# A fused attention and expert kernel: two transposes, one turn of score maxima and one cast put elsewhere in hand-written engine orders

## The chip, the cores and the metric

The kernel runs on all 8 cores of one Trainium2 chip. Each core works on 4 of the 32 sequences, with no traffic between cores. The metric is the device time in microseconds (us) of the slowest core. Line numbers such as L1143 are those of the kernel before.

## The reference

A block of cross-attention and a mixture of experts, both added to the residual x and scaled by a tanh of a gate:

```python
x = x + jnp.tanh(g_xattn[0]) * attention(_layernorm(x), ctx_1024, ctx_1024, mask, Wq, bq, Wk, bk, Wv, bv, Wo, bo)   # 16 heads of 8
x = x + jnp.tanh(g_ffn[0]) * experts(_layernorm(x), Wm, bm, expert_emb, W1, b1, W2, b2, Wo, bo)

# experts: 8 heads of 16 per token, 16 experts of 64 hidden, the two best are taken
h = x @ Wm + bm
t = h.reshape(bs * L_ * H, HD)
w = jax.nn.softmax(t @ expert_emb, axis=-1)
topw, topi = jax.lax.top_k(w, K)
hmid = jax.nn.gelu(jnp.einsum('td,edi->tei', t, W1) + b1, approximate=False)
eo = jnp.einsum('tei,eio->teo', hmid, W2) + b2
comb = (jnp.take_along_axis(eo, topi[:, :, None], axis=1) * topw[:, :, None]).sum(axis=1)
return comb.reshape(bs, L_, d) @ Wo + bo
```

The sizes: x and context are 32 x 128 x 128, float32, with a padding mask over the keys.

## The kernel before

A core's 4 sequences make 2 halves of 2 sequences (N = 256 tokens). Each engine has one instruction list written out by hand; semaphores (`wait_ge`, `then_inc`) are the only order between engines, so an engine that waits holds up everything behind it in its list.

**Attention.** For each sequence b, TensorE makes 4 peak products (L946, L967) in the two banks `peak_bank`; VectorE takes their maxima into `m_sb` (L456). `max_turn(b)` (L985) transposes the maxima into `turn_bank`, VectorE's `shift(b)` (L461) makes the shifts of them, and TensorE adds these to the scores (`score_masks`, `scores` L1008, `shifted` L1018). ScalarE takes the exponentials (`exps`, L799); `values_sum` and `weights_sum` (both L1027) make the numerator and the denominator, which VectorE divides (`denominator` L499, `attended` L504). `attn_out(g)` (L1050) projects a half; `residual` (L509) gives x2, whose layer norm is `xn` (`ln2`, L446; the reciprocal root is GpSimd's, L289).

**From x2 to h.** `x2_turn(g)` (L921 by way of `halves_turn`) transposes xn into `turn_bank`, ScalarE copies it to `x2T` (L863, L881), `h_proj(g)` (L1066) multiplies by Wm into `mix_bank` or `turn_bank`. ScalarE's `h_split` writes h twice with its bias: rounded to bf16 (`h_part[.., 0, ..]`, L783, semaphore `h_high`) and in float32 (`hT`, L836, `h_full`). The rest is split into two more bf16 parts: h_left (L492), its cast (L494) and the low part (L487), by VectorE for g = 0 and by GpSimd for g = 1 (L347 to L351). SyncE stores the parts to DRAM and loads them back as the stacked operand `h_stk`; the first 4 units' operand is made on the core by `first_stacks` (L1118) and `ahead_copy` (L617).

**Experts.** 32 units n, 16 for each half: `first_product(n)` (L1143) into banks 0 to 3, ScalarE's Gelu into `hid` (L893), and for each 2 units one `second_product(k)` (L1160), which is issued 2 units behind. `first_product(n)` waits for Gelu n - 2. `behind(n)` puts other work between the units: it is called after `first_product(n)` and ahead of the second product of an odd n.

**Gates.** `logits(g)` (L1074) go to VectorE: best (L529), lg_sh (L534), tie (L540, two float32 operands in SBUF), top, hot, lg, the second best in the same way, and for g = 1 an exponential out of tanh (ScalarE's `gates_tanh` L871, `gate_root` L576, `gate_over` L582, `gate_rise` L588). GpSimd makes the shares and their parts (L384 to L398). `gates_turn(g)` (L1088) transposes them, `gates_copy(g)` (L621) copies them, and `repeat_gates(k)` (L1107) spreads them over the rows of output k; `gated_held(k)` (L632) multiplies on VectorE. `repeat_gates(0)` waits until VectorE has read the second logits (`lg2_ready`), and `repeat_gates(3)` until `gated_held(1)` is done, because they share two banks.

## Time and profile before

| | us |
|---|---|
| median of 3 runs (lowest, highest) | 93.86 (93.74, 94.02) |
| the profiled execution's own time | 93.58 |
| its span, slowest core (all cores 91.4 to 92.0) | 92.0 |
| outside the span | 1.58 |
| TensorE busy | 82.6 (90%) |
| VectorE busy | 61.5 (67%) |
| ScalarE busy | 60.9 (66%) |
| GpSimd busy | 39.2 (43%) |

Times in the trace are counted from the span's start on core 0, the slowest. PE is TensorE's matmuls, PEld its weight loads, DVE VectorE, ACT ScalarE, POOL GpSimd, SP SyncE. Rows of a timeline that stand for several instructions can overlap their neighbours, since the engines are pipelined; the ends of matmuls are modelled.

### The profile page before, as it was taken

How to read it: one execution, taken by the hardware profiler on the slowest of the kernel's cores; microseconds unless marked ns; L12 is line 12 of the kernel's file. 1: busy time of each engine (PE TensorE's matmuls, PEld its weight loads, DVE VectorE, ACT ScalarE, POOL GpSimd, SP SyncE). 2: the span in 40 equal slices, each digit the busy share in tenths (PEclk: the TensorE clock that was granted, in tenths of full speed). 3: DMA queues.
4: the chain of work that ended last, by engine and by line, in shares of the span. 5: the costliest groups of instructions: out<-in, count | busy, mean ns of one | idle time of the engine just before them, and what ended most of it. 6: DMA issues, size and time to landing. Idle time of an engine off the chain costs nothing.

```text
span 92.0 us, 2296 instructions; the slowest of 8 cores (91.4 to 92.0 us)
## 1 busy us (share of the span) xinstructions
PE 82.6 (90%) x710; PEld 35.5 (39%) x710; DVE 61.5 (67%) x137; ACT 60.9 (66%) x88; POOL 39.2 (43%) x54
## 2 busy tenths in 40 slices
PE   3996989997999999998999499999999999998970
PEld 1344523422856325636433123233323532334560
DVE  1049589475395898267688736999995765587840
ACT  3344893594990170197998499999988979795210
POOL 6930621129899102000000328703568999753200
PEclk9999999999999999999999999999999999999999
DMA  2999991000000000022400002223000000000012
GB/s 10 240 186 285 344 307 65 0 0 7 4 11 7 0 0 0 7 86 86 128 7 0 0 0 89 89 85 86 0 0 7 0 0 0 0 4 7 0 43 71
DMA packets 4801, 5.20 MB, mean 57 GB/s; under 512 B 326, under 2 KB 4022, under 8 KB 4662
## 3 DMA queue, kind: packets, MB, share of 16 engines
q1 hardware_dynamic: 4646, 4.85, 19.3%
q10 hardware_dynamic: 144, 0.21, 0.6%
q8 instruction: 6, 0.10, 0.4%
q14 instruction: 5, 0.04, 0.1%
HBM read 3.98 MB, written 1.05 MB: 55 GB/s over the span
## 4 chain that ended last, share of the span: by engine, by line
PE 61%; DVE 13%; issue 10%; ACT 5%; DMA 4%; POOL 2%; DVEq 1%; ACTq 0%; POOLq 0%
PE psum L1160 12%; PE psum L946 9%; PE psum L1143 8%; PE psum L1027 6%; PE psum L1008 5%; DMA x_sb<-x 4%; PE psum L967 4%; PE psum L1107 3%; PE psum L1176 2%; PE psum L921 2%; POOL rs L289 2%; ACT hid L893 2%; PE psum L1066 1%; PE psum L1050 1%; ACT L875 1%
## 5 line engine op out<-in xcount | busy, mean ns | idle before, releaser
L893 ACT ACTIVATE hid<-psum 128x1024 f32<-128x1024 f32 x32 | 31.1, 1024 | 2.2 <-PE psum L1143 2.2
L1143 PE MATMUL psum<-h_stk,w_stk 128*128 128x512 bf16 x64 | 18.4, 381 | 0.2 <-ACT hid L893 0.2
L1160 PE MATMUL psum<-hid,sb_e 128*32 128x512 f32 x128 | 17.0, 603 | 0.0
L289 POOL TENSOR_TENSOR rs<-ve,minus_half 128x2 f32<-128x2 f32 x4 | 3.0, 738 | 23.7 <-DVE ve L441 23.7
L456 DVE TENSOR_REDUCE m_sb<-psum 128x4 f32<-128x512 f32 x16 | 10.5, 686 | 2.9 <-PE psum L967 2.9
L799 ACT ACTIVATE prob<-psum 128x1024 f32<-128x1024 f32 x8 | 7.8, 1023 | 5.5 <-PE psum L1018 5.5
L377 POOL TENSOR_TENSOR w_rep<-w_rep 128x512 f32<-128x512 f32 x7 | 8.8, 1277 | 3.3 <-DVE w_rep L650 2.3
L1143 PEld LDWEIGHTS psum<-h_stk,w_stk 128*128 128x128 bf16 x64 | 4.7, 97 | 13.8 <-issue 12.7
L499 DVE RECIPROCAL rden<-psum 128x128 f32<-128x128 f32 x4 | 3.8, 958 | 4.0 <-PE psum L1027 4.0
L946 PE MATMUL psum<-mask_qb,identb 128*128 128x512 bf16 x16 | 6.1, 381 | 0.4 <-DVE m_sb L456 0.3
L632 DVE TENSOR_TENSOR w_rep<-psum,prob 128x512 f32<-128x512 f32 x8 | 5.3, 677 | 1.1 <-PE psum L1107 1.1
L967 PE MATMUL psum<-k_diag,q_quads 128*128 128x512 bf16 x16 | 5.9, 380 | 0.0
L1107 PE MATMUL psum<-gT,repb 128*128 128x256 bf16 x32 | 5.4, 272 | 0.5 <-DVE w_rep L638 0.3
L909 PE MATMUL psum<-warm 128*128 128x512 bf16 x8 | 3.6, 625 | 1.6 <-DVE warm L659 1.6
L946 PE MATMUL psum<-mask_kb,identb 128*128 128x512 bf16 x16 | 4.6, 378 | 0.3
L1160 PEld LDWEIGHTS psum<-hid,sb_e 128*32 128x32 f32 x128 | 2.7, 108 | 5.0 <-issue 4.8
L1008 PE MATMUL psum<-q_diag,k_full 32*128 32x512 f32 x32 | 4.6, 640 | 0.0
L1107 PEld LDWEIGHTS psum<-gT,repb 128*128 128x128 bf16 x32 | 3.0, 97 | 3.9 <-issue 1.8
L632 DVE TENSOR_TENSOR w_rep<-psum,v_blk 128x512 f32<-128x512 f32 x4 | 2.7, 689 | 2.6 <-PE psum L1107 2.6
L461 DVE TENSOR_TENSOR shifts<-psum,sb_a 128x512 bf16<-128x512 f32 x4 | 2.8, 690 | 2.4 <-PE psum L985 2.4
L1027 PE MATMUL psum<-prob,v_blk 128*32 128x128 f32 x128 | 4.3, 276 | 0.0
L1027 PE MATMUL psum<-prob,sb_d 128*32 128x128 f32 x128 | 4.3, 275 | 0.0
(144 smaller groups left out, 141.9 us busy)
## 6 DMA issues: line engine op xcount, KB each, us to landing
sb_e<-pack_e SPq DMA_DIRECT2D x1, 1032.0 KB, 10.9
w_raw<-w SPq DMA_DIRECT2D x1, 512.0 KB, 8.9
sb_d<-pack_d SPq DMA_DIRECT2D x1, 384.0 KB, 7.2
h_scr<-h_part SPq DMA_DIRECT2D x2, 192.0 KB, 2.4
h_stk<-h_scr SPq DMA_DIRECT2D x1, 384.0 KB, 4.3
h_stk<-h_scr SPq DMA_DIRECT2D x1, 288.0 KB, 3.3
mask_qi<-mask_q SPq DMA_DIRECT2D x1, 256.0 KB, 5.3
sb_c<-pack_c SPq DMA_DIRECT2D x1, 256.0 KB, 6.0
```

Of the source, the lines that this page charges most:

```text
L377: nc.gpsimd.tensor_tensor(z[:, g, 0, f, :], z[:, g, 0, f, :], z[:, g, 1, f, :], ALU.add).then_inc(z_sum, 1)
L456: nc.vector.reduce_max(m_sb[:, b, i, 0:IN_QUAD], peak_bank[k % 2].rearrange("p (j n) -> p j n", n=S), AXX).then_inc(m_ready, 1)
L632: nc.vector.tensor_tensor(gate_rows(z, k).rearrange("p f n -> p (f n)"), rep_bank(k)[:, :], held(k), ALU.mult).then_inc(rep_read, 1)
L799: nc.scalar.activation(prob[:, b % PROB_BUFS, 2 * h:2 * h + 2, :].rearrange("p i n -> p (i n)"), psum[:, 2 * h:2 * h + 2, :].rearrange("p ...
L893: nc.scalar.activation(hid[:, n % HID_BUFS, :], psum[:, slot:slot + 2, :].rearrange("p k n -> p (k n)"), ACT.Gelu).then_inc(hid_sb, 1)
L946: mm(dst[:, :], identb[:, :], mask_tile[:, b, :].unsqueeze(1).broadcast_to([P, IN_QUAD, S]), start=True, stop=False, skip_group_check=True)
L967: mm(peak_bank[k % 2], q_quads[:, g, i, first:first + S], k_diag[:, b, :, :].rearrange("p j n -> p (j n)"), start=False, stop=True, skip_g ...
L1008: mm(score_bank[i], k_full[rows, g, first:first + S], q_diag[rows, b, :, :].rearrange("p j n -> p (j n)"), start=False, stop=False, skip_g ...
L1027: last = mm(dst[c * 32:(c + 1) * 32, :], factor(c, j), prob[:, b % PROB_BUFS, c, j * S:(j + 1) * S], start=(j == 0), stop=(j == IN_QUAD - 1))
L1107: last = mm(rep_bank(k)[:, odd * N:(odd + 1) * N], repb[:, first:first + P], gT[:, g, pair, :], start=True, stop=True)
L1143: last = mm(bank[2 * (n % 2) + k], w1_stk[:, tile * P:(tile + 1) * P], h_stk[:, g, pair, :].rearrange("p f n -> p (f n)"), start=True, sto ...
L1160: last = mm(y_bank[k % 2][t * 32:(t + 1) * 32, :], at["w2"][:, tile * 32:(tile + 1) * 32], hid[:, slot, t % 2 * 2 * N:(t % 2 + 1) * 2 * N] ...
```

## The change

Seven edits, all of them of order or place:

- TensorE: `max_turn(1)` ahead of `scores(1)`; `x2_turn(0)` writes `peak_bank[1]`, stands with `h_proj(0)` ahead of `scores(3)`, and waits for the last maxima in place of the last shift; the 3 matmuls of `keep_warm(3)`, whose results nobody reads, are gone.
- TensorE, experts: `x2_turn(1)` from behind `first_product(6)` to behind `second_product(2)`, which is the third; `h_proj(1)` from unit 7 to unit 8; `logits(1)` from behind `first_product(8)` to behind `second_product(3)`.
- ScalarE: the copy of `x2T`, `h_split(1)` and `gates_tanh(1)` one unit later each; for g = 0 the bf16 write of h is left out.
- VectorE: that bf16 write becomes a cast out of `hT` (new L493) for g = 0; `attended(2)` ahead of `h_parts(0)`; `gates_copy(0)` ahead of `peak_logit(1, 2)`.

```diff
--- before.py
+++ after.py
@@ -489,6 +489,9 @@
             def h_parts(g):
 
                 dve.wait_ge(h_full, g + 1)
+                if g == 0:
+                    nc.vector.tensor_copy(h_part[:, g, 0, :], hT[:, g, :]).then_inc(h_high, 1)
+                dve.wait_ge(h_high, g + 1)
                 nc.vector.tensor_tensor(h_left[:, g, :], hT[:, g, :], h_part[:, g, 0, :], ALU.subtract).then_inc(h_rest, 1)
                 dve.wait_ge(h_rest, g + 1)
                 nc.vector.tensor_copy(h_part[:, g, 1, :], h_left[:, g, :]).then_inc(h_mid, 1)
@@ -703,10 +706,10 @@
             ln2(0)
             shift(3)
             denominator(2)
+            attended(2)
             h_parts(0)
             low(0, h_part, h_left, h_mid, h_low)
             peak_logit(0, 1)
-            attended(2)
             logits_shift(0)
             ahead_copy()
             best_ranks(0)
@@ -736,8 +739,8 @@
             gate_root(1)
             chosen(1, 1)
             leave_out(1)
+            gates_copy(0)
             peak_logit(1, 2)
-            gates_copy(0)
             second_ties(1)
             gate_over(1)
             gated_held(0)
@@ -830,10 +833,14 @@
                     nc.scalar.activation(q_diag[:, g * SEQ:(g + 1) * SEQ, j, :], q_full[:, g, :].rearrange("p (b n) -> p b n", n=S),
                                          ACT.Copy, scale=col(C_HEAD + j)).then_inc(q_diag_ready[g], 1)
 
+            def h_full_copy(g, source):
+
+                with_bias(g, hT[:, g, :], source, h_ps, C_BM, h_full)
+
             def h_split(g, source):
 
                 with_bias(g, h_part[:, g, 0, :], source, h_ps, C_BM, h_high)
-                nc.scalar.activation(hT[:, g, :], source[:, 0:N], ACT.Identity, bias=col(C_BM)).then_inc(h_full, 1)
+                h_full_copy(g, source)
 
             keys_high(0)
             keys(0)
@@ -860,8 +867,8 @@
             exps(2, 0)
             exps(2, 1)
             act.wait_ge(x2T_ps, 1)
-            nc.scalar.copy(x2T[:, 0, :], turn_bank[:, 0:N]).then_inc(x2T_sb, 1)
-            h_split(0, mix_bank)
+            nc.scalar.copy(x2T[:, 0, :], peak_bank[1][:, 0:N]).then_inc(x2T_sb, 1)
+            h_full_copy(0, mix_bank)
             exps(3, 0)
             exps(3, 1)
 
@@ -876,12 +883,12 @@
 
             def behind(n):
 
-                if n == 6:
+                if n == 7:
                     act.wait_ge(x2T_ps, 2)
                     nc.scalar.copy(x2T[:, 1, :], turn_bank[:, 0:N]).then_inc(x2T_sb, 1)
-                if n == 7:
+                if n == 8:
                     h_split(1, turn_bank)
-                if n == 10:
+                if n == 11:
                     gates_tanh(1)
 
             for n in range(HALVES * UNITS):
@@ -1054,10 +1061,10 @@
                 pe.wait_ge(x2n_ready, g + 1)
                 pe.wait_ge(x2_ready, g + 1)
                 if g == 0:
-                    pe.wait_ge(shifts_ready, SEQS)
+                    pe.wait_ge(m_ready, QUADS * SEQS)
                 else:
                     pe.wait_ge(lg2_ready, 1)
-                halves_turn(g, x2n, turn_bank, x2T_ps)
+                halves_turn(g, x2n, (peak_bank[1], turn_bank)[g], x2T_ps)
 
             def h_proj(g):
                 pe.wait_ge(x2T_sb, g + 1)
@@ -1236,8 +1243,8 @@
             score_masks(1, 0)
             peak_mask(2, 0)
             score_masks(1, 1)
+            max_turn(1)
             scores(1)
-            max_turn(1)
             peak_product(2, 0)
             peak_mask(2, 1)
             shifted(1)
@@ -1268,12 +1275,11 @@
             score_masks(3, 1)
             values_sum(2)
             max_turn(3)
-            scores(3)
             x2_turn(0)
             weights_sum(2)
             h_proj(0)
+            scores(3)
             shifted(3)
-            keep_warm(3)
             logits(0)
             keep_warm(2)
             first_stacks()
@@ -1284,12 +1290,8 @@
 
             def behind(n):
 
-                if n == 6:
-                    x2_turn(1)
-                if n == 7:
+                if n == 8:
                     h_proj(1)
-                if n == 8:
-                    logits(1)
                 if n in GATES_AT:
                     gates_turn(GATES_AT.index(n))
                 for k in REP_AT.get(n, ()):
@@ -1307,6 +1309,10 @@
                     second_product((n - Y_LAG) // 2)
                 if n == 3:
                     attn_out(1)
+                if n == 7:
+                    x2_turn(1)
+                if n == 9:
+                    logits(1)
             sum_experts(1, (0, 1))
             project_first()
             project_last()
```

In TensorE's list, the turn of the second sequence's maxima (`max_turn(1)`, L985, L992 after) stands against the scores (L1008, L1015 after). Before:

```order
L946 MATMUL psum<-mask_qb,identb 128x512
L946 MATMUL psum<-mask_kb,identb 128x512 x2
L1008 MATMUL psum<-q_diag,k_full 128x512 x4
L985 MATMUL psum<-sb_b,m_sb 128x128
L967 MATMUL psum<-k_diag,q_quads 128x512
L946 MATMUL psum<-mask_qb,identb 128x512
L1018 MATMUL psum<-shifts,ones 128x512 x4
```

And after:

```order
L953 MATMUL psum<-mask_qb,identb 128x512
L953 MATMUL psum<-mask_kb,identb 128x512 x2
L992 MATMUL psum<-sb_b,m_sb 128x128
L1015 MATMUL psum<-q_diag,k_full 128x512 x4
L974 MATMUL psum<-k_diag,q_quads 128x512
L953 MATMUL psum<-mask_qb,identb 128x512
L1025 MATMUL psum<-shifts,ones 128x512 x4
```

Between the turn and the matmuls with its shifts there are now the 4 score matmuls too.

In TensorE's list from the last `max_turn` to the first logits: L921 (L928 after) is `x2_turn(0)`, L1066 (L1073) `h_proj(0)`, L1008 (L1015) `scores(3)`. Before:

```order
L985 MATMUL psum<-sb_b,m_sb 128x128
L1008 MATMUL psum<-q_diag,k_full 128x512 x4
L921 MATMUL psum<-sb_b,xn 128x128 x2
L1027 MATMUL psum<-prob,sb_d 32x128 x16
L1066 MATMUL psum<-xT,sb_d 128x256
L1018 MATMUL psum<-shifts,ones 128x512 x4
L977 MATMUL psum<-warm 128x512 x3
L1074 MATMUL psum<-sb_e,hT 128x128 x2
L977 MATMUL psum<-warm 128x512 x2
```

And after:

```order
L992 MATMUL psum<-sb_b,m_sb 128x128
L928 MATMUL psum<-sb_b,xn 128x128 x2
L1034 MATMUL psum<-prob,sb_d 32x128 x16
L1073 MATMUL psum<-xT,sb_d 128x256
L1015 MATMUL psum<-q_diag,k_full 128x512 x4
L1025 MATMUL psum<-shifts,ones 128x512 x4
L1081 MATMUL psum<-sb_e,hT 128x128 x2
L984 MATMUL psum<-warm 128x512 x2
```

The scores have moved behind `h_proj(0)`, and three warm matmuls are gone.

In TensorE's list around the second x2, units 6 to 9: L1143 (L1150 after) is the first product, L1160 (L1167) the second, L1074 (L1081) the logits. Before:

```order
L1143 MATMUL psum<-h_stk,w_stk 128x512 x2
L921 MATMUL psum<-sb_b,xn 128x128 x2
L1143 MATMUL psum<-h_stk,w_stk 128x512 x2
L1066 MATMUL psum<-xT,sb_d 128x256
L1160 MATMUL psum<-hid,sb_e 32x512 x4
L1143 MATMUL psum<-h_stk,w_stk 128x512 x2
L1074 MATMUL psum<-sb_e,hT 128x128 x2
L1143 MATMUL psum<-h_stk,w_stk 128x512 x2
L1160 MATMUL psum<-hid,sb_e 32x512 x4
```

And after:

```order
L1150 MATMUL psum<-h_stk,w_stk 128x512 x4
L1167 MATMUL psum<-hid,sb_e 32x512 x4
L928 MATMUL psum<-sb_b,xn 128x128 x2
L1150 MATMUL psum<-h_stk,w_stk 128x512 x2
L1073 MATMUL psum<-xT,sb_d 128x256
L1150 MATMUL psum<-h_stk,w_stk 128x512 x2
L1167 MATMUL psum<-hid,sb_e 32x512 x4
L1081 MATMUL psum<-sb_e,hT 128x128 x2
```

Unit 7 and the third second product now stand ahead of the transposes, and unit 9 and the fourth second product ahead of the logits.

## Rows read from the trace of the kernel before

**Rows 1.** The profile page, its first line.

```profile
span 92.0 us, 2296 instructions; the slowest of 8 cores (91.4 to 92.0 us)
```

**Rows 2.** TensorE's waits: who waited <- for whom: us, times, longest.

```profile
PE psum L921 <- DVE xn L446: 1.9, 2, 1.4
...
PE psum L1018 <- DVE shifts L461: 0.5, 1, 0.5
```

**Rows 3.** The expert stage: stretch, length, busy us (instructions) by engine, clock.

```profile
55.00:84.00 29.00, 28.48 (x200) 10.00 (x200) 22.81 (x39) 26.89 (x31) 18.75 (x25) 1.00 0.10 29
```

**Rows 4.** Timeline, first two sequences: start, us, engine, line, operation [idle before].

```profile
20.14 1.14 PE L1008 MATMUL psum<-q_diag,k_full 32*128 32x512 f32 x8
...
21.21 0.33 PE L985 MATMUL psum<-sb_b,m_sb 128*128 128x128 f32 x1
...
21.64 0.69 DVE L461 TENSOR_TENSOR shifts<-psum,sb_a 128x512 bf16<-128x512 f32 x1 [1.62 <-PE psum L985]
...
22.48 0.40 PE L1018 MATMUL psum<-shifts,ones 32*128 32x512 bf16 x4 [0.51 <-DVE shifts L461]
```

**Rows 5.** Timeline, the first x2 to the first logits' shift.

```profile
35.26 0.59 DVE L446 TENSOR_SCALAR xn<-x,mv,rs 128x128 f32<-128x128 f32 x2
...
36.90 0.44 PE L921 MATMUL psum<-sb_b,xn 128*128 128x128 f32 x2
...
38.28 0.70 PE L1066 MATMUL psum<-xT,sb_d 128*128 128x256 f32 x2
...
38.49 0.96 DVE L499 RECIPROCAL rden<-psum 128x128 f32<-128x128 f32 x1 [1.79 <-PE psum L1027]
...
39.45 0.47 ACT L836 ACTIVATE hT<-psum,sb_a 128x256 f32<-128x256 f32 x1
...
40.02 0.43 DVE L492 TENSOR_TENSOR h_left<-hT,h_part 128x256 f32<-128x256 f32 x1 [0.57 <-ACT hT L836]
...
40.55 0.29 DVE L494 CAST h_part<-h_left 128x256 bf16<-128x256 f32 x1
...
41.82 0.42 DVE L534 TENSOR_TENSOR lg_sh<-psum,best 128x256 f32<-128x256 f32 x1
```

**Rows 6.** Timeline, the engines around the second x2.

```profile
49.10 1.94 ACT L893 ACTIVATE hid<-psum 128x1024 f32<-128x1024 f32 x2 [0.34 <-PE psum L1143]
...
51.41 0.60 DVE L446 TENSOR_SCALAR xn<-x,mv,rs 128x128 f32<-128x128 f32 x2 [0.65 <-POOL rs L289]
...
52.37 0.41 PE L921 MATMUL psum<-sb_b,xn 128*128 128x128 f32 x2 [1.38 <-DVE xn L446]
...
52.87 0.37 ACT L881 COPY xT<-psum 128x256 f32<-128x256 f32 x1 [1.25 <-PE psum L921]
...
53.14 1.03 ACT L893 ACTIVATE hid<-psum 128x1024 f32<-128x1024 f32 x1
...
53.38 0.67 PE L1066 MATMUL psum<-xT,sb_d 128*128 128x256 f32 x2 [0.18 <-ACT xT L881]
```

**Rows 7.** The chain that ended last, behind them: start, us, what.

```profile
54.05 0.99 PE psum L1160 x8
...
55.05 0.54 PE psum L1143 x2
...
55.59 0.46 PE psum L1074 x4
```

**Rows 8.** Timeline, VectorE's and GpSimd's work for the gates.

```profile
43.34 0.41 DVE L540 SCALAR_TENSOR_TENSOR tie<-lg_sh,sb_e 128x256 f32<-128x256 f32 x1
...
56.50 0.42 DVE L529 TENSOR_REDUCE best<-psum 128x16 f32<-128x256 f32 x1 [0.56 <-PE psum L1074]
...
57.54 0.67 POOL L394 TENSOR_TENSOR share_left<-share,parts 128x256 f32<-128x256 f32 x1
...
57.56 0.93 DVE L540 SCALAR_TENSOR_TENSOR tie<-lg_sh,sb_e 128x256 f32<-128x256 f32 x1
...
65.80 0.38 PE L1107 MATMUL psum<-gT,repb 128*128 128x256 bf16 x2 [0.20 <-DVE w_rep L632]
```

## The prediction

> **What bounds the kernel now.** I read the page first: the span is 92.0 us [rows 1], the execution's own time 93.58, so 1.58 lie around it, and the median of the runs is 93.86, 0.28 above this execution. All sums below are differences, taken off 93.58 and carried to the median unchanged. Then the stages: from 55 to 84 us TensorE is busy 28.48 of 29.0 us at a granted clock of 1.00, the upper of its two levels (2.4 GHz), ScalarE 26.9 [rows 3]. So in the expert units a microsecond is won only if TensorE gets there earlier. Then TensorE's waits: it stood 0.51 us for the second sequence's shifts [rows 2, 4] and 1.38 us for the second half's normalised x2 [rows 2, 6]. Last the chain that ended last and the timeline: from the second logits on, VectorE works nearly without a break until the gated output that frees a bank for TensorE's repeat at 65.80, where TensorE had waited 0.20 us [rows 8]. Behind that point TensorE is full. So there are three places to cost: the 0.51 at 22 us, the path from x2 to the first logits at 36 to 42 us, and the stretch from the second x2 to the repeat at 65.80. All times below are those of before; a gain at one place is carried as a shift of all that lies behind it.
>
> **The early turn (A).** Now the scores of sequence 1 start at 20.14, the turn of the maxima at 21.21, VectorE's shifts start at 21.64 after 1.62 us of idleness, and the matmuls that need them start at 22.48, 1.27 after the turn [rows 4]. VectorE was idle from 20.02, so the maxima are complete by then, and the turn can start at about 20.2. The shifts are then usable at 20.2 + 1.27 = 21.5. TensorE's own work between is unchanged in sum, so it arrives at 22.48 - 0.51 = 21.97, with the shifts waiting. The wait goes whole: **0.51**, 0.50 taken. The order behind waits on the maxima of the next sequence, whose products now come 0.27 later against the turn but 0.24 to 0.5 earlier by the clock of the trace, since the stall stood just behind them. No load from outside fixes a time behind it, so the half microsecond travels. If the stall only moves on to another wait it is worth nothing: bounds 0 to 0.51.
>
> **From x2 to the first gates (B).** Now xn ends at 35.26 + 0.59 = 35.85, but the transposes start at 36.90 behind the scores [rows 5]. At the second x2 the same pair shows the plain latency: xn ends at 52.01, the transposes start at 52.37, 0.36 [rows 6]. So the new start is 35.85 + 0.36 = 36.21, **0.69 earlier**. The bank is another one because the old still holds the maxima that the shifts read. `h_proj(0)` started 1.38 after the transposes with the denominator's matmuls between; that stays, so it starts 0.69 earlier, at 37.59. hT ended at 39.92, as the second of two passes of ScalarE; it is the only one now, so it ends at 39.92 - 0.69 = 39.23 less most of a pass of 0.47, about 38.85 [rows 5].
>
> VectorE has another order. The reciprocal starts 0.69 earlier, at 37.80, and ends at 38.76. `attended(2)` follows it; it needs the reciprocal's result, which costs about 0.17, and 0.28 for itself: 39.2. It was hidden behind the split before, between the best and lg_sh (gap 0.1), so now it is on the path. Then the new cast: no row has it, but the cast of h_left has the same size and types, 0.29 [rows 5], and 0.1 for its own semaphore. It starts at 39.13 (consecutive operations overlap by 0.08), so h_left starts at 39.13 + 0.29 + 0.10 = 39.52 instead of 40.02. From there to lg_sh nothing on the path changes, 1.80 us: lg_sh at 41.32 instead of 41.82, **0.50 earlier** [rows 5]. The bounds: if the cast is hidden wholly the gain is 0.69, and if `attended` and the cast cost what they take one after the other with full latencies it is 0.40. The logits come in time: TensorE has scores and shifts after the projection, 37.59 + 0.70 + 1.14 + 0.40 less overlap [rows 4, 5], so logits from about 39.7, and VectorE wants them at 40.8. The last sequence's two exponentials have the size of two Gelus, 1.94 [rows 6]: 41.7 at the latest, just ahead of the gates' exponential, which comes behind lg_sh. The 3 warm matmuls filled a wait for hT; gone they give nothing by themselves, because `first_stacks` still waits for the low part. Through lg_sh, the exponential and the table load the first Gelu moves the same 0.50, and so does TensorE's first unit. A + B: the units start 1.0 earlier.
>
> **The second x2 and the logits (C).** Here I count in B's shift only (-0.50); A moves before and after alike. The Gelu pair of units 4 and 5 ends at 51.04 [rows 6], now 50.54. `first_product(7)` needs it: 50.54 + 0.14 (as x2T's copy ends at 53.24 and h_proj starts at 53.38) = 50.68. Unit 7 takes 0.54 and the second product 0.99 [rows 7], to 52.21. The normalised x2 allowed the transposes at 52.37 - 0.50 = 51.87, so **the wait of 1.38 is filled** with 1.53 of work, and the turn starts at 52.21. Now ScalarE pays: its copy starts 0.50 after the turn (52.37 to 52.87), and Gelu 7 stands behind it, 0.27 after the copy's start, 1.03 long [rows 6]: 52.21 + 0.50 + 0.27 + 1.03 = 54.01. `first_product(9)` waits for it, 54.15, then 0.54 + 0.99: the logits start at 55.68. Before they started at 55.59 [rows 7]. So **the logits come 0.09 later** relative to B's gain of 0.50. What is queued behind the logits on VectorE is the whole of the second gates. hT for them is there at 52.21 + 0.50 + 0.51 + 1.64 = 54.86; the 1.64 is the first half's way from h_proj to hT [rows 5].
>
> From the logits to the repeat at 65.80 VectorE is the limit. Two stretches of it are longer than their work [rows 7, 8]. Best starts at 56.50, 0.45 after the logits' modelled end (55.59 + 0.46 = 56.05), against about 0.1 at other handovers (the turn at 21.21 + 0.33, the shifts at 21.64 [rows 4]). And tie takes 0.93 where the first half's took 0.41 [rows 8]; it started at 57.56 together with GpSimd's subtraction at 57.54. After, best starts at 56.59 and tie at 57.65, while GpSimd's chain, which goes by the shares and B, runs 0.50 early: its subtraction is at 57.04 to 57.71. They overlap by 0.06 instead of all of it, so I take the **0.52** as gone: the repeat at 65.80 + 0.09 - 0.52 = 65.37, a gain of 0.43. The Trainium skill speaks against that: "GPSIMD Engine Reference", section "1. Specifications", has GpSimd sharing SBUF interfaces with VectorE, with contention for instructions with two SBUF inputs. Our 0.93 against 0.41 agrees. By that rule GpSimd's next operation, a cast, would still slow tie, and the gain would be -0.09 instead of 0.43; that is rival 1 below.
>
> The 0.35 before best I leave, since no row explains it. Bounds of C: loss of 0.09 with both, and at the top TensorE's own arrival. It was there at 65.60, and 1.53 of its work (unit 9 and the fourth second product) now lies ahead of the logits: by work alone 65.60 + 0.09 - 1.53 = 64.16. On the way it waits for GpSimd's parts and for VectorE's reading of the second logits, whose chains are 0.50 early at most, so I take half of these 1.64, 0.8, as the top: B and C together are worth -0.09 to 0.8, taken at **0.43**.
>
> **Edits costed at nothing.** The swap of `gates_copy(0)` and the second best: VectorE does both one after the other either way; the copy needs the gate transposes, which TensorE makes ahead of unit 13; were they late, the second best would wait with the copy and pay the lateness in full. `gates_tanh(1)` a unit later: VectorE wants its result only behind tie, top and an output's copy, which cover it; without them it would cost a Gelu's 1.03 at most. The second h's store and load go by GpSimd's low part, 0.50 early, while unit 16 comes at most 0.8 early: if they had no slack at all, that would show as 0.3 in rival 2 and nothing in the forecast.
>
> **Sum.** A 0.50 + (B and C) 0.43 = 0.93. The execution: 93.58 - 0.93 = 92.65; the median: 93.86 - 0.93 = **92.93**.
>
> **The rivals.**
> Rival 1, tie stays slow or another 0.5 of VectorE's chain appears: C gives -0.09, total 0.41, 93.45. For it: GpSimd has work at that time in either case. Against: the slow one lay exactly on a two-operand subtraction. Chance 0.22.
> Rival 2, VectorE's chain loses both the 0.52 and the wait of 0.35 before best, and TensorE is the limit: total 0.5 + 0.8 = 1.3, 92.55. For it: what VectorE did right before best is now long done. Against: if best starts earlier, tie falls on the subtraction again. Chance 0.15.
> Rival 3, the early turn does nothing (the stall goes to the next maxima or exponentials): total 0.43, 93.43. Against: ScalarE and VectorE both stood idle there. Chance 0.08.
> Rival 4, slower: the late logits. Counted from `first_product(6)` the logits now come 0.59 later (0.09 + 0.50), because Gelu 7 stands behind a copy that stands behind the second product. What pays for it is what comes ahead, A + B = 1.0. If less than 0.31 of that arrives, with tie as slow as before, the kernel is more than 0.28 slower; with nothing of it, 0.59: 94.45. For it: ScalarE is idle about 0.6 us before that copy in the new order, a new wait. Against: A and B rest on plain waits. Chance 0.06; between 0.31 and 0.87 arriving, no change: 0.09.
> My forecast 0.40.
>
> **How the numbers follow.** 0.3% of 93.86 is 0.28 us, about what a measurement of this kernel can tell from no change. The likeliest case has its own range from the bounds of B (0.40 to 0.69) and a few tenths at C: 92.65 to 93.25. For 8 in 10 rivals 1 to 3 are taken in: 92.45 to 93.6. Faster: 0.40 + 0.22 + 0.15 + 0.08 = 0.85, less some of rivals 1 and 3, which lie only 0.13 beyond the bound: 0.80. Within 0.3%: 0.09 and 0.05 of these, 0.14. Slower 0.06.
>
> **What would show it.** In the profile after: no wait of TensorE for shifts at 22 us; the first x2's transposes about 1.2 us earlier than 36.90 and the first Gelu about 1.0 earlier; the wait of 1.38 gone, with about 0.6 us of ScalarE's idleness ahead of the second x2T copy; the logits' start near 55.68 - 0.50 = 55.2; tie near 0.41; the repeat that stood at 65.80 near 64.9, with TensorE waiting some 0.3 for it. Wrong would make me: a new wait behind the early turn, tie still at 0.9, or GpSimd's parts or the load holding TensorE.

## The result, and the profile after

| | before | after |
|---|---|---|
| median, 4 runs each | 93.87 us (93.74 to 94.02) | 92.61 us (92.48 to 92.88) |
| ratio, 95% interval | | 0.9869 (0.9841 to 0.9898) |
| profiled execution | 93.58 | 92.48 |

The kernel is 1.2 to 1.3 us faster; the interval is 0.96 to 1.49 us. The forecast, 92.93, is 0.32 above the median, inside its range of 92.45 to 93.6. Three executions of the experiments below (94.53 us of B alone, 95.01 with GpSimd's subtraction held, 94.94 of the kernel before) fell in a slower state of the chip and are left out of the ratios.

The page of the kernel after, whose slowest core is now core 7:

```profile
span 90.9 us, 2292 instructions; the slowest of 8 cores (90.4 to 90.9 us)
```

The expert stage of the same execution, the columns as in [rows 3]:

```profile
55.00:84.00 29.00, 27.99 (x202) 9.85 (x200) 21.90 (x39) 25.45 (x30) 18.60 (x25) 1.00 0.10 29
```

In these 29 us TensorE now has a microsecond without work (27.99 busy, 28.48 before), at the same clock of 1.00. It comes to the stage earlier and then waits more. TensorE's waits from 50 to 66 us say for whom:

```profile
PE psum L1150 <- ACT hid L900: 0.4, 2, 0.3
...
PE psum L1095 <- POOL parts L398: 0.4, 1, 0.4
...
PE psum L1114 <- DVE w_rep L635: 0.4, 1, 0.4
```

The 1.38 us for the normalised x2 [rows 2, 6] are gone. In their place stand 0.4 for Gelus, 0.4 for GpSimd's parts and 0.4 for VectorE's gated output, where the last was 0.2 before.

Cores start their loads at slightly different moments, so I compare by a mark inside the kernel: the matmuls that add the shifts of sequence 1 (22.48 in [rows 4], 22.17 after). Counted from there the repeat stands at the same time within 0.04 us on all 8 cores, before and after.

**The early turn.** One row of before that was not shown, the last key masks ahead of the scores:

```profile
19.61 0.59 PE L946 MATMUL psum<-mask_kb,identb 128*128 128x512 bf16 x2
```

And after, the timeline of the same place:

```profile
19.93 0.59 PE L953 MATMUL psum<-mask_kb,identb 128*128 128x512 bf16 x2
...
20.36 0.27 PE L992 MATMUL psum<-sb_b,m_sb 128*128 128x128 f32 x1
...
20.56 1.14 PE L1015 MATMUL psum<-q_diag,k_full 32*128 32x512 f32 x8
...
20.74 0.69 DVE L461 TENSOR_TENSOR shifts<-psum,sb_a 128x512 bf16<-128x512 f32 x1 [0.39 <-PE psum L992]
...
22.17 0.40 PE L1025 MATMUL psum<-shifts,ones 32*128 32x512 bf16 x4
```

From those masks to the shifts' matmuls it was 22.48 - 19.61 = 2.87 us, now 22.17 - 19.93 = 2.24: 0.63 won. The row at 22.17 names no wait. VectorE's shifts (20.74) run beside the scores (20.56).

**From x2 to the first gates.** The rows that answer to [rows 5]:

```profile
34.94 0.59 DVE L446 TENSOR_SCALAR xn<-x,mv,rs 128x128 f32<-128x128 f32 x2
...
35.89 0.41 PE L928 MATMUL psum<-sb_b,xn 128*128 128x128 f32 x2 [0.31 <-DVE xn L446]
...
37.45 0.96 DVE L502 RECIPROCAL rden<-psum 128x128 f32<-128x128 f32 x1 [1.07 <-PE psum L1034]
...
38.58 0.29 DVE L507 TENSOR_TENSOR attnT<-psum,rden 128x128 f32<-128x128 f32 x1 [0.17 <-DVE rden L502]
...
38.79 0.28 DVE L493 CAST h_part<-hT 128x256 bf16<-128x256 f32 x1
...
39.18 0.43 DVE L495 TENSOR_TENSOR h_left<-hT,h_part 128x256 f32<-128x256 f32 x1
...
40.97 0.42 DVE L537 TENSOR_TENSOR lg_sh<-psum,best 128x256 f32<-128x256 f32 x1
```

The transposes start 0.36 after xn (35.89 against 34.94 + 0.59), as at the second x2 before. From the mark to lg_sh it was 41.82 - 22.48 = 19.34, now 40.97 - 22.17 = 18.80: 0.54 won. `attended(2)` at 38.58 and the new cast at 38.79 are on the path, as foreseen, between the reciprocal and h_left.

**The second x2 and the logits.** The rows that answer to [rows 6]:

```profile
48.28 1.94 ACT L900 ACTIVATE hid<-psum 128x1024 f32<-128x1024 f32 x2 [0.34 <-PE psum L1150]
...
51.88 0.44 PE L928 MATMUL psum<-sb_b,xn 128*128 128x128 f32 x2
...
52.41 0.37 ACT L888 COPY xT<-psum 128x256 f32<-128x256 f32 x1 [0.70 <-PE psum L928]
...
52.67 1.03 ACT L900 ACTIVATE hid<-psum 128x1024 f32<-128x1024 f32 x1
...
55.37 0.71 PE L1081 MATMUL psum<-sb_e,hT 128*128 128x128 f32 x4
```

And the chain's row of the logits, which answers to the last of [rows 7]:

```profile
55.44 0.64 PE psum L1081 x4
```

The logits with their weight loads (PEld), before and after:

```profile
55.21 0.63 PEld L1074 LDWEIGHTS psum<-sb_e,hT 128*128 128x128 f32 x4
...
55.42 0.61 PE L1074 MATMUL psum<-sb_e,hT 128*128 128x128 f32 x4
```

```profile
55.37 0.52 PEld L1081 LDWEIGHTS psum<-sb_e,hT 128*128 128x128 f32 x4 [0.84 <-issue]
```

The turn has no wait any more. ScalarE's copy starts 0.53 behind it and the Gelu 0.26 behind that. From the mark the logits' row started at 55.42 - 22.48 = 32.94, and now at 55.37 - 22.17 = 33.20: 0.26 later. They also last longer, 0.71 in the timeline where it was 0.61, so they end 0.36 later. Before, their weight loads began 0.21 ahead of them; now they begin together.

**The gates.** VectorE, GpSimd and the repeat, answering to [rows 8]:

```profile
56.19 0.42 DVE L532 TENSOR_REDUCE best<-psum 128x16 f32<-128x256 f32 x1 [2.21 <-PE psum L1081]
...
56.72 0.67 POOL L394 TENSOR_TENSOR share_left<-share,parts 128x256 f32<-128x256 f32 x1
...
57.24 0.43 DVE L543 SCALAR_TENSOR_TENSOR tie<-lg_sh,sb_e 128x256 f32<-128x256 f32 x1
...
64.97 0.38 PE L1114 MATMUL psum<-gT,repb 128*128 128x256 bf16 x2 [0.36 <-DVE w_rep L635]
```

Best starts 0.11 behind the logits' end (55.37 + 0.71), where it was 0.47 (56.50 against 55.42 + 0.61), so from the mark it stands where it stood: 34.02 both times. Tie takes 0.43 and not 0.93. The repeat is at 64.97 - 22.17 = 42.80 from the mark, against 65.80 - 22.48 = 43.32: 0.52 won. TensorE waits 0.4 us for it.

### The profile page after: what moved, and what is told of

Read it like the earlier page. It is cut to its first block, busy times and chain, and to the rows that moved or that the text cites. A ratio compares the mean times of both kernels' runs of the same rounds, so it can differ in the third digit from the quotient of the medians.

```text
span 90.9 us, 2292 instructions; the slowest of 8 cores (90.4 to 90.9 us)
## 1 busy us (share of the span) xinstructions
PE 81.3 (89%) x707; PEld 34.5 (38%) x707; DVE 61.4 (68%) x138; ACT 60.6 (67%) x87; POOL 39.4 (43%) x54
## 4 chain that ended last, share of the span: by engine, by line
PE 62%; DVE 10%; issue 10%; ACT 8%; DMA 4%; POOL 2%; DVEq 1%; ACTq 0%; POOLq 0%
PE psum L1167 13%; PE psum L1150 10%; PE psum L953 9%; PE psum L1034 7%; ACT hid L900 5%; PE psum L974 4%; DMA x_sb<-x 4%; PE psum L1015 4%; PE psum L1114 3%; PE psum L1183 2%; PE psum L928 2%; PE psum L1057 1%; ACT L882 1%; PE psum L940 1%; PE psum L1025 1%
## 5 line engine op out<-in xcount | busy, mean ns | idle before, releaser
L1150 PE MATMUL psum<-h_stk,w_stk 128*128 128x512 bf16 x64 | 18.5, 381 | 0.6 <-ACT hid L900 0.6
L1167 PE MATMUL psum<-hid,sb_e 128*32 128x512 f32 x128 | 17.0, 604 | 0.0
L1150 PEld LDWEIGHTS psum<-h_stk,w_stk 128*128 128x128 bf16 x64 | 4.8, 97 | 13.3 <-issue 12.3
L1167 PEld LDWEIGHTS psum<-hid,sb_e 128*32 128x32 f32 x128 | 2.6, 108 | 5.1 <-issue 4.9
L1015 PE MATMUL psum<-q_diag,k_full 32*128 32x512 f32 x32 | 4.6, 640 | 0.0
L823 ACT ACTIVATE q_quads<-psum,sb_a 32x256 bf16<-32x256 f32 x8 | 3.7, 464 | 0.7 <-PE psum L940 0.5
```

The source lines that it names most:

```text
L1015: mm(score_bank[i], k_full[rows, g, first:first + S], q_diag[rows, b, :, :].rearrange("p j n -> p (j n)"), start=False, stop=False, skip_g ...
L1150: last = mm(bank[2 * (n % 2) + k], w1_stk[:, tile * P:(tile + 1) * P], h_stk[:, g, pair, :].rearrange("p f n -> p (f n)"), start=True, sto ...
L1167: last = mm(y_bank[k % 2][t * 32:(t + 1) * 32, :], at["w2"][:, tile * 32:(tile + 1) * 32], hid[:, slot, t % 2 * 2 * N:(t % 2 + 1) * 2 * N] ...
```

## The experiments

All ratios are to the kernel before on the same chip; the changed kernel's is that of the result. "Repeat" is the time from the mark to the third wait for the repeat's bank (65.80 before), "logits" that to the second half's logits, both on core 3 of each trace, except before (core 0) and the changed kernel (core 7); "best" and "tie" are VectorE's operations for them.

| kernel | ratio (95%) | logits | best | tie takes | repeat |
|---|---|---|---|---|---|
| before | 1 | 32.94 | 34.02 | 0.93 | 43.32 |
| changed | 0.9869 (0.9841 to 0.9898) | 33.20 | 34.02 | 0.43 | 42.80 |
| A alone | 0.9931 (0.9913 to 0.9949) | 32.93 | 34.01 | 0.93 | 43.30 |
| changed without A | 0.9926 (0.9908 to 0.9943) | 33.20 | 34.02 | 0.43 | 42.82 |
| B alone | 0.9922 (0.9906 to 0.9938) | 32.44 | 33.24 | 0.61 | 42.68 |
| C alone | 1.0059 (1.0042 to 1.0076) | 33.69 | 34.88 | 0.59 | 43.83 |
| A and B | 0.9850 (0.9823 to 0.9876) | 32.43 | 33.24 | 0.59 | 42.66 |
| logits and turn a place earlier | 0.9875 (0.9851 to 0.9898) | 32.59 | 33.38 | 0.43 | 42.87 |
| the same, tanh earlier | 0.9870 (0.9840 to 0.9900) | 32.60 | 33.38 | 0.42 | 42.89 |
| 8 satisfied waits ahead on VectorE | 1.0004 (0.9981 to 1.0028) | 32.95 | 33.66 | 0.69 | 43.19 |
| GpSimd's subtraction held | 1.0024 (1.0007 to 1.0041) | 32.96 | 34.04 | 0.42 | 43.59 |
| changed, logits earlier | 0.9855 (0.9826 to 0.9885) | 32.60 | 33.39 | 0.42 | 42.87 |
| changed, warm matmuls back | 0.9865 (0.9832 to 0.9897) | 33.21 | 34.02 | 0.43 | 42.81 |
| changed, gates copy back | 0.9862 (0.9830 to 0.9894) | 33.21 | 34.02 | 0.45 | 42.83 |

**The early turn alone, and the changed kernel without it.**

```diff
-            scores(1)
             max_turn(1)
+            scores(1)
```

> Before, with only the early turn (max_turn(1) ahead of scores(1)). Theory (plain shift): the 0.5 us wait for the shifts of sequence 1 is gone and all behind it, the second logits and the repeat at 65.80 too, is 0.5 to 0.65 us earlier: ratio about 0.994. VectorE's 0.35 before best and the 0.93 of tie stay. Rival (the stall moves on): another wait of TensorE between 23 and 36 us takes it back, ratio 0.998 or more.

> The changed kernel with the turn of sequence 1 put back behind its scores. Theory (plain shift): 0.5 to 0.65 us slower than the changed kernel, ratio to the kernel before about 0.993. Rival (A was worth nothing): ratio as the changed kernel, 0.987.

Measured: 0.9931 alone, 0.65 us. In the changed kernel it is worth the difference of 0.9869 and 0.9926, 0.53 us with the two intervals' width about it; from the mark its rows are those of the changed kernel within 0.02 us. The theory of the plain shift holds: behind the mark the trace of A alone is that of before within 0.02 us, best and tie included. The rival, a stall that moves on, falls.

**The first half's edits alone (B).**

```diff
-            scores(3)
             x2_turn(0)
             weights_sum(2)
             h_proj(0)
+            scores(3)
             shifted(3)
-            keep_warm(3)
```

With the other bank, VectorE's cast of the high part and `attended(2)` ahead of it, as in the change.

> Before, with only the first half's edits: the first x2's transposes and projection ahead of the last scores in another bank, the cast of the high part on VectorE, attended(2) earlier, three warm matmuls gone. Theory: first_stacks and the first Gelu 0.5 earlier, the second logits and the repeat 0.5 earlier, ratio about 0.995, since GpSimd's subtraction moves along and tie stays at 0.93. If the short wait before best (0.35) goes with the position of VectorE's instructions, it is gone here too, since two instructions more stand ahead of it. Rival (the gain is swallowed by a wait for the exponentials or the table load): ratio 0.998 or more.

Measured: 0.9922, 0.73 us. The logits come 0.50 earlier, as expected, but the repeat 0.64, and tie does not stay at 0.93, which the theory had. The logits' row and the row of best, core 3:

```profile
54.69 0.61 PE L1077 MATMUL psum<-sb_e,hT 128*128 128x128 f32 x4
...
55.49 0.41 DVE L532 TENSOR_REDUCE best<-psum 128x16 f32<-128x256 f32 x1
```

Best starts 0.19 behind the logits' end, against 0.47 before, and VectorE is busy with an output's copy (54.82, 0.75 long) until then. So the wait is shorter by 0.28; in the changed kernel, where VectorE is free, all of 0.36 is gone. Tie falls to 0.61.

**The expert units' edits alone (C).**

```diff
-                if n == 6:
-                    x2_turn(1)
-                if n == 7:
+                if n == 8:
                     h_proj(1)
-                if n == 8:
-                    logits(1)
...
+                if n == 7:
+                    x2_turn(1)
+                if n == 9:
+                    logits(1)
```

With ScalarE's and VectorE's orders as in the change.

> Before, with only the expert units' edits (second x2 turned behind the third second product, projection, logits, ScalarE's copy, split and tanh later, gates_copy(0) ahead of the second best). Theory (VectorE's gate chain sets the end): TensorE's wait of 1.38 us is gone, but the logits start 0.6 to 0.7 later than 55.59; tie falls to about 0.42 because GpSimd's subtraction is past, and the 0.35 before best goes: the repeat at 65.80 is 0.2 to 0.3 earlier, ratio 0.997. Rival (TensorE sets the end, so its filled wait is won): the repeat a microsecond earlier, ratio 0.990 or less. Rival (late logits cost in full): 0.6 slower, ratio 1.006.

Measured: 1.0059, **0.55 us slower**. The mark, the logits, best, tie and the repeat, core 3:

```profile
22.36 0.40 PE L1018 MATMUL psum<-shifts,ones 32*128 32x512 bf16 x4 [0.51 <-DVE shifts L461]
...
56.05 0.71 PE L1074 MATMUL psum<-sb_e,hT 128*128 128x128 f32 x4
...
57.24 0.42 DVE L529 TENSOR_REDUCE best<-psum 128x16 f32<-128x256 f32 x1 [2.72 <-PE psum L1074]
...
58.30 0.59 DVE L540 SCALAR_TENSOR_TENSOR tie<-lg_sh,sb_e 128x256 f32<-128x256 f32 x1
...
66.19 0.38 PE L1107 MATMUL psum<-gT,repb 128*128 128x256 bf16 x2 [0.44 <-DVE w_rep L632]
```

The wait of 1.38 us is filled, and nothing of it is won. The logits start 0.75 later from the mark (56.05 - 22.36), best stands 0.48 behind their end, and the repeat is at 66.19 - 22.36 = 43.83, 0.51 later, with TensorE waiting 0.44 for it. The theory's 0.997 missed. Its mechanism held, VectorE's chain sets the end, but both of its credits were too large: the short wait before best stayed, and tie still took 0.59. The last rival, that the late logits cost nearly in full, came closest. Core 3 stands for all but core 5, whose rows are 0.16 later from the mark.

**A and B without C.** The two kernels' edits together, C's left out.

> Before, with the early turn and the first half's edits, without the expert units' edits. Theory (the gain is all in these two, and the expert units' edits cost about 0.1): the repeat and the end 0.7 earlier by B and 0.86 by A, together about 1.4 to 1.5 us, ratio about 0.985, and 0.1 us faster than the changed kernel. Rival (the filled wait of 1.38 us is part of the gain): ratio 0.990 or more.

Measured: 0.9850, 1.40 us faster than before, as the sum of 0.65 and 0.73 says. The expectation gave A 0.86; from the masks ahead of the mark it won 0.63. TensorE's longest wait on core 3 from 50 to 66 us, and below it the mark, VectorE's hot (L566) and the repeat:

```profile
PE psum L924 <- DVE xn L446: 1.4, 1, 1.4
```

```profile
21.24 0.40 PE L1021 MATMUL psum<-shifts,ones 32*128 32x512 bf16 x4
...
57.41 0.89 DVE L566 TENSOR_TENSOR hot<-tie,top 128x256 f32<-128x256 f32 x1
...
63.90 0.38 PE L1110 MATMUL psum<-gT,repb 128*128 128x256 bf16 x2
```

TensorE still stands 1.4 us for the normalised x2, and this kernel is still not slower than the changed one: the repeat comes at 63.90 - 21.24 = 42.66 from the mark, 0.14 earlier, without a wait. The ratios' intervals overlap, so the runs alone don't separate the two; the traces do: the repeat is at 42.66 to 42.67 on all 8 cores here and at 42.80 to 42.84 in the changed kernel. So C cost 0.14 us of what A and B gave.

**The turn and the logits one place earlier, in the changed kernel, and then the tanh.**

```diff
-                if n == 8:
-                    h_proj(1)
+                if n == 7:
+                    x2_turn(1)
+                if n == 9:
+                    logits(1)
...
                 if n == 7:
-                    x2_turn(1)
-                if n == 9:
-                    logits(1)
+                    h_proj(1)
```

> The changed kernel with x2_turn(1) one place earlier (ahead of the third second product), h_proj(1) right behind that product and logits(1) ahead of the fourth one. Theory (the changed kernel is bound by VectorE's gates, which its late logits hold up, the kernel without the units' edits by TensorE): the logits start 0.3 to 0.4 earlier than in the changed kernel by the same reference, with half a microsecond of the wait still filled, so it is faster than both, ratio 0.982 to 0.985. Rival (only the filled wait counts, so less filling is slower): ratio 0.988 or more.

Measured: 0.9875. The logits are 0.6 earlier than in the changed kernel, the repeat is not: 42.87. My theory said faster than both, and it missed. VectorE's gate_root (L579) and hot, core 3:

```profile
57.65 0.50 DVE L579 TENSOR_SCALAR ex<-th 128x256 f32<-128x256 f32 x1 [0.34 <-ACT th L878]
...
58.07 0.41 DVE L566 TENSOR_TENSOR hot<-tie,top 128x256 f32<-128x256 f32 x1
```

gate_root starts 0.34 late, because the tanh stands behind a Gelu on ScalarE. So I moved the tanh:

```diff
-                if n == 11:
+                if n == 10:
                     gates_tanh(1)
```

> The version with the second x2 turned right behind first_product(7) and the logits ahead of the fourth second product, now with gates_tanh(1) a unit earlier again, where ScalarE stood idle for 0.79 us. Theory (VectorE's wait of 0.34 for the tanh is what held the repeat): that wait is gone, TensorE waits no more than 0.1 for the repeat, and the repeat comes 0.25 earlier, level with the version without the units' edits: ratio about 0.985. Rival (the repeat was held elsewhere on VectorE): no change, ratio 0.9875.

Measured: 0.9870, repeat 42.89, nothing won. The rows:

```profile
56.14 0.42 DVE L543 SCALAR_TENSOR_TENSOR tie<-lg_sh,sb_e 128x256 f32<-128x256 f32 x1
...
57.67 0.28 DVE L579 TENSOR_SCALAR ex<-th 128x256 f32<-128x256 f32 x1
...
57.86 0.90 DVE L566 TENSOR_TENSOR hot<-tie,top 128x256 f32<-128x256 f32 x1
...
56.24 0.85 POOL L394 TENSOR_TENSOR share_left<-share,parts 128x256 f32<-128x256 f32 x1
...
57.77 0.71 POOL L398 TENSOR_TENSOR parts<-share_left,parts 128x256 bf16<-128x256 f32 x1
...
58.73 0.61 PE L1095 MATMUL psum<-identb,parts 128*128 128x128 bf16 x8 [0.25 <-POOL parts L398]
...
59.44 0.69 DVE L624 COPY gT<-psum 128x1024 bf16<-128x1024 bf16 x1 [0.15 <-PE psum L1095]
```

GpSimd's first subtraction, at 56.24, is slowed by tie, but tie is not. gate_root comes at once and takes 0.28. But hot, with two float32 operands in SBUF, now starts 0.09 behind GpSimd's second subtraction and takes 0.90 in place of 0.41. The same hot took 0.89 in A and B and 0.90 in B alone.

Slow as it is, hot is not what holds the repeat here. The operation behind it (L572) still starts 0.18 earlier from the mark than with the later tanh, 37.16 against 37.34. Then `gates_copy(0)` (L624), which the change put ahead of the second best, stands 0.15 for the gates' transposes (L1095), and these waited 0.25 for GpSimd's parts. From the mark the copy starts at 37.74, with the later tanh at 37.71 and in the changed kernel at 37.65; the repeats follow in that order, 42.89, 42.87 and 42.80. In A and B, where the copy stands behind the second best, hot starts at 36.17 (36.16 here) and takes as long, and the repeat is at 42.66. So the stated rival (held elsewhere on VectorE) is what happened. No run has the early logits with the copy in its old place.

**The wait before best: eight satisfied waits at the start of VectorE's list, on the kernel before.**

```diff
+            for _ in range(8):
+                dve.wait_ge(warm_ready, 1)
```

> Before, with 8 waits that are already satisfied put at the start of VectorE's list, so that each of its instructions stands 8 places later. Theory (the 0.37 us before best, which stayed in the kernel with the expert units' edits alone and went where two VectorE instructions had been added, goes with the position in the instruction stream): best starts about 0.1 behind the logits instead of 0.47, 0.35 earlier, tie then falls into GpSimd's subtraction or the one before it, and the repeat at 65.80 is 0 to 0.2 earlier because TensorE was there only 0.20 later: ratio 0.998 to 1.000. Rival (it belongs to what runs beside it, GpSimd's or ScalarE's work): best stays at 56.50, ratio 1.000.

Measured: 1.0004. The logits, best, tie and GpSimd's first subtraction, core 3:

```profile
55.00 0.61 PE L1076 MATMUL psum<-sb_e,hT 128*128 128x128 f32 x4
...
55.71 0.42 DVE L529 TENSOR_REDUCE best<-psum 128x16 f32<-128x256 f32 x1 [0.20 <-PE psum L1076]
...
56.77 0.69 DVE L540 SCALAR_TENSOR_TENSOR tie<-lg_sh,sb_e 128x256 f32<-128x256 f32 x1
...
57.14 0.85 POOL L394 TENSOR_TENSOR share_left<-share,parts 128x256 f32<-128x256 f32 x1
```

Best starts 0.10 behind the logits' end (55.00 + 0.61), 0.36 earlier from the mark, with nothing changed but the place of the instructions in VectorE's stream. What ran beside it did not move (the logits are at 32.95 from the mark, GpSimd's subtraction at 35.09 and 35.06 before), so the rival falls. Tie takes 0.69, and GpSimd's subtraction 0.85 instead of 0.67: they now slow each other. And hot, at 58.76, falls 0.10 behind GpSimd's second subtraction and takes 0.90, which takes back most of the gain. The repeat is 0.13 earlier, too little for the runs to tell.

**GpSimd's subtraction held until tie is done, on the kernel before.**

```diff
                 pool.wait_ge(part_ready, 3 * g + 1)
+                if g == 0:
+                    pool.wait_ge(rank_ready[0], 2)
```

> Before, with GpSimd's subtraction (L394, at 57.54) held until the second tie is done. Theory (the 0.93 of tie is the shared access to SBUF of two operations with two operands each): tie takes 0.41 to 0.45, while GpSimd's parts come 0.6 later and TensorE waits for them 0.2 to 0.4 at the gates' transposes: ratio 0.998 to 1.002. Rival (tie is slow for another reason): tie stays at 0.93.

Measured: 1.0024, a little slower. Tie and the subtraction, core 3:

```profile
56.76 0.42 DVE L542 SCALAR_TENSOR_TENSOR tie<-lg_sh,sb_e 128x256 f32<-128x256 f32 x1
...
57.33 0.67 POOL L396 TENSOR_TENSOR share_left<-share,parts 128x256 f32<-128x256 f32 x1 [0.55 <-DVE tie L542]
```

Tie takes 0.42 at the same place from the mark where it took 0.93. That shows the cause of the 0.93. The price is GpSimd's parts, and with them the gates' transposes and the repeat, 0.27 later.

**Logits earlier, in the changed kernel.** `logits(1)` ahead of the fourth second product, the turn and the projection as changed.

```diff
+                if n == 9:
+                    logits(1)
                 if n in GATES_AT:
...
                 if n == 7:
                     x2_turn(1)
-                if n == 9:
-                    logits(1)
```

> The changed kernel with logits(1) ahead of the fourth second product, nothing else moved. Theory (the late logits hold VectorE's gates and the end): they start 0.45 to 0.5 earlier, TensorE stands idle for hT about that long, and the repeat comes earlier by less than its wait of 0.36, because VectorE then waits for the tanh, which stands behind a Gelu: ratio 0.985 to 0.987. Rival (TensorE's idleness counts in full): 0.4 slower, ratio 0.991.

Measured: 0.9855, in the expected range, with the logits 0.60 earlier; but the repeat is at 42.87, 0.07 later than in the changed kernel. So the trace shows no gain from it. The copy of the gates starts at 37.71 from the mark here too, with the transposes ahead of it waiting 0.21 for GpSimd's parts.

**The warm matmuls and the gates' copy.**

```diff
             shifted(3)
+            keep_warm(3)
             logits(0)
```

> The changed kernel with the 3 warm matmuls back ahead of the first logits. Theory (they cost nothing and their removal gave nothing, since first_stacks waits for the low part): the logits for the first half come 0.6 later, at about the time that VectorE wants them, so at most 0.1 us slower: ratio 0.987 to 0.988; the granted clock stays 1.00 either way. Rival (they were part of the gain): ratio 0.990 or more.

```diff
-            gates_copy(0)
             peak_logit(1, 2)
+            gates_copy(0)
```

> The changed kernel with gates_copy(0) back behind the second best. Theory (VectorE does both one after the other): the same time, the copy's wait for the transposes covered, ratio 0.987, the first repeat 0.3 later than with the swap but the third gated output unmoved. Rival (the copy waits for the transposes, so the swap costs): 0.2 faster without it.

Measured: 0.9865 and 0.9862; in the traces the repeat moves by 0.01 and 0.03 us. Both edits were worth nothing, as costed. The first repeat, expected 0.3 later with the copy put back, came 0.02 to 0.03 later.

## Why the prediction was right, and where it was not

**What bounds the kernel.** Right: VectorE's gates held the repeat before and hold it after (TensorE waits 0.4 us there), and behind it TensorE is full. One of the signs named for being wrong did come, TensorE waiting for GpSimd's parts, 0.4 us. It did not hold the repeat in this kernel, where VectorE comes to the copy of the gates 0.22 behind the end of the transposes and TensorE still waits for VectorE at the repeat.

**A, the early turn.** The mechanism is right, the term too small: 0.50 forecast, 0.63 in the trace, 0.65 in the runs. The wait of 0.51 went whole. The other 0.12 come from how the matmuls follow one another: the mask matmul at 21.59 and the one with the shifts now overlap (21.86 to 22.17, where a busy time of 0.38 had passed in full), and the turn of the maxima is packed between masks and scores. My upper bound, the wait itself, was no bound.

**B, from x2 to the first gates.** 0.50 forecast, 0.54 measured at lg_sh, 0.51 to 0.53 at the first stacks and the first Gelu. The start 0.36 behind xn, the projection, and the cast and `attended(2)` as what is new on the path all show.

**C, the step that failed in its parts.** The forecast for B and C together was 0.43, out of B's 0.50, a loss of 0.09 at the logits and a gain of 0.52 at tie. At the repeat it measured 0.52, but the terms are others. The Gelu path was sized rightly, pair to logits 7.09 us (48.28 to 55.37; forecast 48.60 to 55.68, 7.08), and the logits start where they were put, at 33.20 from the mark (55.68 - 22.48). But their end is 0.36 later than before, and not 0.09. Of the difference 0.17 is the start compared against it: I took the chain's 55.59 of before, where the row starts at 55.42. That is also why they start 0.76 later than in B alone, where 0.59 was forecast. The other 0.10 is their length, 0.71 in place of 0.61, with the weight loads no longer begun under the matmuls ahead. Against that stood the wait before best, which I left in the path because no row explained it. It went, from 0.47 to 0.11, with B's two instructions on VectorE. That the two errors cancel, 0.36 each, is luck: best stands at 34.02 from the mark in both kernels. Tie's share came as costed, 0.43 against 0.93.

**The sum.** 0.93 was forecast. The trace gives 0.63 + 0.52 = 1.15 at the repeat, and the runs 1.26: A is 0.13 of the difference, B and C at the repeat 0.09. Behind the repeat 0.08 more is won: VectorE's last output starts at 65.98 from the mark (88.15 - 22.17), against 66.58 (89.06 - 22.48). That makes 1.23 in the trace, and the rest lies within the spread of the runs.

**The rivals.** Rival 1 (tie stays slow) did not come. The Trainium skill ("GPSIMD Engine Reference", section "1. Specifications") has GpSimd's SBUF interfaces shared with VectorE, with contention for VectorE instructions with two SBUF inputs. The traces agree, with 0.93 for tie against 0.42 when only GpSimd's subtraction was held. Whether a cast of GpSimd would slow tie the changed kernel hardly tests: its cast, at 57.52, lay over only the last 0.15 us of tie. Rival 2 was more than half right: both of its conditions came, the 0.52 and the wait before best, and its time of 92.55 is nearer to the measured 92.61 than my 92.93. What did not come is TensorE as the limit, since the later logits took back what best had won. In A and B, where the logits stay early, TensorE waits for nothing at the repeat. Rival 3 falls with A alone. Rival 4, the late logits, was given 6 in 100 for the whole change; its mechanism is what C alone shows, 0.55 us slower when nothing comes ahead to pay for it. What I did not say is what my own terms held: A and B alone at 0.50 + 0.50 = 1.0, all three at 0.93, so C at -0.07. It measured -0.14 at the repeat. I wrote of the filled wait of 1.38 us as if it were a gain, and the kernel with that wait left standing is as fast or faster.

## What to carry to other kernels

Before a wait on the busiest engine is filled, look what the filling is put ahead of. Here it stood ahead of the logits, the start of the chain that sets the end: filling 1.38 us pushed them back 0.76 and lost 0.14 us with A and B, 0.55 alone. Before a wait is costed as won, cost it alone with the rest of the change taken out. When VectorE and GpSimd both work on SBUF, look which two-operand operations of the two overlap, before and after: here four kernels in which tie came clear of the full overlap (B, A and B, the satisfied waits, the tanh earlier) had hot slowed instead, 0.89 or 0.90 in place of 0.41. And after each gain read again what the next operation of the chain waits for: with the logits earlier it was the copy of the gates.

## What the runs showed of the hardware that I had not expected

- A gap of 0.37 us ahead of one VectorE instruction, its wait already satisfied, belongs to the instruction's place in the stream. It stays when only other engines' orders or the order of its own later instructions change (A alone, C alone, GpSimd's subtraction held: 0.47 or 0.48 behind the logits' end) and goes when 2 or 8 instructions more stand ahead (the changed kernel, 0.11; the eight waits, 0.10). What the engine does in it, such as fetching instructions, no run here shows.
- Two-operand operations of VectorE and GpSimd slow each other by how they meet: VectorE's 0.41 became 0.93 when it started 0.02 behind GpSimd's, 0.89 or 0.90 when 0.09 to 0.10 behind (hot in those four kernels), and 0.59 or 0.61 when GpSimd started 0.28 or 0.29 behind it, 0.69 at 0.37 behind; GpSimd then took 0.85 in place of 0.67. In the changed kernel with the logits and the tanh earlier GpSimd started 0.10 behind tie, and only GpSimd paid: tie 0.42 at 56.14, the subtraction 0.85 at 56.24. In the changed kernel a start 0.52 behind, with 0.15 of overlap left, cost nothing.
- In C alone tie took 0.59 although GpSimd's first subtraction was over. These stood beside it, core 3:

```profile
58.21 0.40 POOL L396 CAST parts<-share_left 128x256 bf16<-128x256 f32 x1
...
58.75 0.67 POOL L398 TENSOR_TENSOR parts<-share_left,parts 128x256 bf16<-128x256 f32 x1
```

Tie (58.30 to 58.89) lies over GpSimd's cast, from 58.21, and the first 0.14 us of its second subtraction. Which of the two slowed it no run separates.
